# Two-layer graph attention on one core: the mean for rows without neighbours by a matmul that opens each accumulator

### Which function is being tuned?

```python
h  = relu(layernorm(x))
Wh = h @ W
e  = leaky_relu((Wh @ a1)[:, None] + (Wh @ a2)[None, :], 0.2)
e  = where(adj == 0, -1e9, e)          # layer 1: -9e15
attention = softmax(e, axis=-1)
x  = x + attention @ Wh                # layer 1: x + elu(attention @ Wh)
```

### Which lines change?

A matmul with 64 contraction rows now opens each of the four accumulators of each chunk. Its weights, tiny_r, are 2^-95 in rows 0 and 32 and zero elsewhere; its data, mean_r, holds the mean of Wh rounded to the matmul's type in row 0, with 1 in the column of the denominator, and what the rounding left out in row 32, with 0 in that column. The values v (and with them the denominator's own column) are raised by a factor of exp(40). The comparison, the predicated copy and two waits go; the reciprocal moves from step 3 to step 2 of the finishing. VectorE makes the rest of the mean once for each phase.

```diff
-                if q == 1:
+                if q == 2:
                     dve.wait_ge(acc_kept, 4 * k + 4)
-                    nc.vector.tensor_scalar(alone[:], acc_sb[:, :, F + 1], 0.0, None,
-                                            ALU.is_equal).then_inc(fix_steps, 1)
-                if q == 2:
-                    nc.vector.copy_predicated(
-                        acc_sb[:, :, 0:FV], alone[:].unsqueeze(2).broadcast_to([P, TC, FV]),
-                        wh_mean[:, ph.odd, :].unsqueeze(1).broadcast_to([P, TC, FV])).then_inc(fix_steps, 1)
-                if q == 3:
-                    dve.wait_ge(fix_steps, 3 * k + 2)
                     nc.vector.reciprocal(rden[:], acc_sb[:, :, F]).then_inc(fix_steps, 1)
...
+            def mean_rest(n, odd):
+
+                dve.wait_ge(mean_kept, n + 1)
+                nc.vector.scalar_tensor_tensor(
+                    out=mean_r[LOW:LOW + 1, odd, 0:F], in0=ps_h[LOW:LOW + 1, 0, 0:F], scalar=1.0 / N,
+                    in1=mean_r[LOW:LOW + 1, odd, 0:F].bitcast(F32), op0=ALU.mult, op1=ALU.subtract).then_inc(mean_low, 1)
...
                     late, at = before(ph, c)
-                    if late is not None:
-                        chunk_ready(late, at, q)
...
+                        if s == SPREAD_AT + 1:
+                            mean_rest(ph.next.p, ph.next.odd)
...
-                nc.scalar.activation(v_col[:], f2_rel[:], ACT.Exp, scale=SLOPE)
+                nc.scalar.activation(v_col[:], f2_rel[:], ACT.Exp, bias=raise_b[:], scale=SLOPE)
...
-                nc.scalar.activation(wh_mean[:, ph.odd, 0:F], ps_h[:, 0, 0:F], ACT.Copy,
+                nc.scalar.activation(mean_r[:, ph.odd, 0:F], ps_h[0:2 * LOW, 0, 0:F], ACT.Copy,
                                      scale=1.0 / N).then_inc(mean_kept, 1)
...
+                    if s == 0:
+                        pe.wait_ge(mean_low, ph.p + 1)
                 for t in range(TC):
                     if kt == 0:
                         wait(pe, acc_kept, 4 * (NC * ph.p + c) + t - 3)
+                        nc.tensor.matmul(acc[t][:, 0:FW], tiny_r[:], mean_r[:, ph.odd, :], start=True, stop=False)
...
-                    nc.tensor.matmul(acc[t][:, 0:FW], hi, v_hi[:, kt, :], start=(kt == 0), stop=False)
+                    nc.tensor.matmul(acc[t][:, 0:FW], hi, v_hi[:, kt, :], start=False, stop=False)
```

More of the change, by code:

```diff
@@ L32 @@
 FLOOR = -80.0
+RAISE = 40.0
+TINY = 2.0 ** -95
+LOW = 32
 class Phase:
@@ L104, in gat_kernel @@
         hmean_b = sb("hmean_b", [P, K2, P])
-        wh_mean = sb("wh_mean", [P, 2, FV])
+        mean_r = sb("mean_r", [2 * LOW, 2, FW], F32R)
+        tiny_r = sb("tiny_r", [2 * LOW, P], F32R)
+        raise_b = sb("raise_b", [P, 1])
         acc_sb = sb("acc_sb", [P, TC, FW])
@@ L127, in gat_kernel @@
         beta_c = sb("beta_c", [P, T])
-        alone = sb("alone", [P, TC], U8)
         rden = sb("rden", [P, TC])
@@ L168, in gat_kernel @@
         mean_kept = sem("mean_kept")
+        mean_low = sem("mean_low")
         beta_stored = sem("beta_stored")
@@ L322, in _ @@
             nc.gpsimd.memset(zero[:], 0.0)
+            nc.gpsimd.memset(raise_b[:], RAISE)
             nc.gpsimd.memset(ident_f[:], 0.0).then_inc(consts_made, 1)
@@ L462, in chunk_end @@
                     if q == 4:
-                        dve.wait_ge(fix_steps, 3 * k + 3)
+                        dve.wait_ge(fix_steps, k + 1)
                         dve.wait_ge(res_loaded[c], 16 * (ph.graph + 1))
@@ L528, in weight_columns @@
                             dve.wait_ge(wcat_made, 4 * n + 2 * k + i + 1)
-                nc.vector.memset(v_hi[:, :, F + 1:F + 2].bitcast(F32), 1.0)
+                nc.vector.memset(v_hi[:, :, F + 1:F + 2].bitcast(F32), 0.0)
                 nc.vector.memset(v_lo[:, :, F + 1:F + 2].bitcast(F32), 0.0)
-                nc.vector.memset(wh_mean[:, :, F:F + 1], 1.0).then_inc(vconst_made, 1)
+                nc.vector.memset(tiny_r[:].bitcast(F32), 0.0)
+                nc.vector.memset(mean_r[:, :, F:FW].bitcast(F32), 0.0).then_inc(vconst_made, 1)
                 dve.wait_ge(vconst_made, 1)
+                for row in (0, LOW):
+                    nc.vector.memset(tiny_r[row:row + 1, :].bitcast(F32), TINY)
+                nc.vector.memset(mean_r[0:1, :, F:F + 1].bitcast(F32), 1.0).then_inc(vconst_made, 1)
             first = opening()[0]
@@ L546, in _ @@
             arguments(0)
+            mean_rest(0, 0)
             for m in range(STEPS - REST_AT):
@@ L553, in _ @@
             for q in range(NQ):
-                chunk_ready(last, NC - 1, q)
                 chunk_end(last, NC - 1, q)
@@ L646, in elu @@
                 j = 16 * ph.graph + 4 * c
-                act.wait_ge(fix_steps, 3 * k + 3)
+                act.wait_ge(fix_steps, k + 1)
                 for t in (q - 3, q - 2):
@@ L708, in tile_turn @@
                 if t == 0:
-                    wait(pe, mean_kept, n)
+                    wait(pe, mean_low, n)
                 for k in range(K2):
@@ L794, in _ @@
             pe.wait_ge(wcat_made, 8)
-            pe.wait_ge(vconst_made, 1)
+            pe.wait_ge(vconst_made, 2)
             maximum_turn(0)
```

### What does the profiler show before the change?

The page is one execution under the profiler, slowest core; times in us unless marked ns, Lnnn a source line. Parts: engine busy times, 40 slices in busy tenths (PEclk is TensorE's granted clock), DMA queues, the critical chain, the costliest instruction groups (busy, mean ns, idle before and its releaser), DMA issues.

```text
span 2032.0 us, 44116 instructions
## 1 busy us (share of the span) xinstructions
PE 1844.5 (91%) x13952; PEld 1770.4 (87%) x13952; DVE 1723.9 (85%) x2883; ACT 1259.1 (62%) x3057; POOL 637.7 (31%) x1066
## 2 busy tenths in 40 slices
PE   3279999999998999899998999989999899999997
PEld 2279999999998999888998989979899898999997
DVE  1078989989897998789987898878989789898997
ACT  2355666667575665667655676556856567566754
POOL 2142342505243150432405234142432415244000
PEclk8689999999999999999998999989999899999999
DMA  7850101453024510326012440124401254000100
GB/s 107 110 105 12 64 1 38 66 75 76 1 52 65 89 49 17 59 43 115 22 33 46 57 98 23 34 47 58 105 12 42 45 67 101 2 22 11 43 22 32
DMA packets 63026, 104.84 MB, mean 52 GB/s; under 512 B 4416, under 2 KB 54336, under 8 KB 58688
## 3 DMA queue, kind: packets, MB, share of 16 engines
q0 software_dynamic: 4608, 33.56, 16.6%
q1 hardware_dynamic: 58176, 68.30, 10.5%
HBM read 185.60 MB, written 16.91 MB: 100 GB/s over the span
## 4 chain that ended last, share of the span: by engine, by line
PE 66%; DVE 14%; DMA 8%; issue 7%; ACT 2%; POOL 1%; DVEq 1%; SPq 0%; ACTq 0%; POOLq 0%
PE acc L761 18%; PE acc L763 18%; PE acc L762 18%; PE ps_w L723 10%; DVE g_lo L389 6%; DMA x_in<-in_x 6%; DVE g_full L374 5%; PE ps_h L711 2%; ACT g_hi L623 1%; DMA beta_b<-beta_rows 1%; DMA g_full<-in_L_gnn_a 1%; DVE expy L476 1%; DVE stat L401 1%; DVE v_lo L432 1%; DMA beta_rows<-beta_r 0%
## 5 line engine op out<-in xcount | busy, mean ns | idle before, releaser
L761 PE MATMUL acc<-v_hi,g_hi 128*128 128x258 f32 x4096 | 1214.8, 297 | 124.7 <-DVE g_lo L389 111.4
L763 PE MATMUL acc<-v_hi,g_lo 128*128 128x258 f32 x4096 | 1168.0, 285 | 0.0
L762 PE MATMUL acc<-v_lo,g_hi 128*128 128x258 f32 x4096 | 1166.3, 285 | 0.0
L623 ACT ACTIVATE g_hi<-g_full 128x1024 fp32r<-128x1024 f32 x512 | 541.9, 1058 | 658.6 <-PE acc L763 564.8
L761 PEld LDWEIGHTS acc<-v_hi,g_hi 128*128 128x128 f32 x4096 | 784.3, 191 | 150.6 <-DVE g_lo L389 101.9
L374 DVE SCALAR_TENSOR_TENSOR g_full<-beta_b,r_col,adj_t 128x512 f32<-128x512 f32 x1024 | 738.7, 743 | 105.6 <-DMA x_in<-in_x 54.9
L762 PEld LDWEIGHTS acc<-v_lo,g_hi 128*128 128x128 f32 x4096 | 785.7, 192 | 2.2
L763 PEld LDWEIGHTS acc<-v_hi,g_lo 128*128 128x128 f32 x4096 | 783.8, 191 | 0.0
L389 DVE TENSOR_TENSOR g_lo<-g_full,g_hi 128x1024 fp32r<-128x1024 f32 x512 | 625.0, 1221 | 102.3 <-ACT g_hi L623 95.9
L334 POOL TENSOR_TENSOR vareps<-moment,eps 128x1 f32<-128x1 f32 x256 | 120.7, 472 | 939.6 <-DVE moment L407 933.3
L723 PE MATMUL ps_w<-wcat,hcol 128*128 128x258 f32 x960 | 249.0, 381 | 0.0
(11 more groups left out here) (60 smaller groups left out, 1155.4 us busy)
## 6 DMA issues: line engine op xcount, KB each, us to landing
adj_t<-in_adj POOLq DMA_DIRECT2D x32, 1024.0 KB, 14.1
x_in<-in_x SPq DMA_DIRECT2D x128, 128.0 KB, 2.6
xres<-in_x SPq DMA_DIRECT2D x32, 512.0 KB, 9.8
out_x<-xres SPq DMA_DIRECT2D x32, 512.0 KB, 3.0
beta_b<-beta_rows SPq DMA_DIRECT2D x16, 768.0 KB, 4.6
beta_b<-beta_rows SPq DMA_DIRECT2D x16, 256.0 KB, 3.9
wcat<-in_L_gnn_W SPq DMA_DIRECT2D x2, 256.0 KB, 13.3
g_full<-in_L_gnn_a SPq DMA_DIRECT2D x2, 256.0 KB, 14.1
```

The lines of the kernel that those rows point to most:

```text
L623: nc.scalar.activation(g_hi[:, s % GS, :, :], g_full[:, s % GS, :, :], ACT.Copy).then_inc(g_hi_made, 1)
L761: nc.tensor.matmul(acc[t][:, 0:FW], hi, v_hi[:, kt, :], start=(kt == 0), stop=False)
L762: nc.tensor.matmul(acc[t][:, 0:FW], hi, v_lo[:, kt, :], start=False, stop=False)
L763: ins = nc.tensor.matmul(acc[t][:, 0:FW], lo, v_hi[:, kt, :], start=False, stop=(kt == T - 1))
```

### How fast was the old version?

| what | before |
|---|---|
| time, median of 3 (lowest to highest) | 2033.93 us (2032.92 to 2033.95) |
| profiled execution: its time, its span | 2034.09 us, 2032.0 us |
| TensorE busy | 1844.5 us, 91% of the span, 13952 matmuls |
| VectorE busy | 1723.9 us, 85% |
| ScalarE busy | 1259.1 us, 62% |
| TensorE waiting at L761 for g_lo of VectorE | 111.4 us in 70 waits |
| chain that ended last | TensorE 66%, VectorE 14%, DMA 8%, issue 7% |
| g_full product (L374), 128x512 | 743 ns each, 1024 times |
| g_lo subtraction (L389), 128x1024 | 1221 ns each, 512 times |

### What was expected?

TensorE was taken to bound the middle of phases, VectorE phase changes and the last phase. Costs of 32 us against 23 us saved gave 9 us slower: 2043 us, between 2027 and 2064; slower by over 0.2% had chance 0.58.

### Did it help?

Slower: a run takes 5.5% more time than it did.

The kernel with the change takes 2144.12 us (median of 4 runs, 2142.61 to 2147.22) against 2033.43 us before: the ratio is 1.055, 95% interval 1.0532 to 1.0568. It is 111 us slower, where 9 us were forecast.

A forecast was written before the change was run, and what follows sets the result against it.

The forecast's parts named there:

- TensorE leads in the middle of a phase, VectorE around the change of phase: Mid-phase, TensorE sets the pace from 716.65 to about 788 us; VectorE does around phase changes and in the last phase.
- 256 openings at the steady distance cost 25 us, the first chunks' partly hidden: Added matmuls: 15 x 12 x 0.12 us is 22 us where TensorE leads; first chunks' openings, mostly hidden, 3 us.
- A 64-row opening may not follow at the full pace, 3 us allowed: A 64-row opening between full 128-row matmuls might start late; no profile row prices it, 3 us in the likeliest case.
- Taking 93 us from VectorE shortens the kernel by 23 us: Removed comparisons and copies count only in VectorE's stretches: 18 us around phase changes, 3 last phase, 1.5 tail, about 23.
- The subtraction for the mean's rest costs 4 us: VectorE's subtraction at the end of each phase: an estimated 0.37 us each, 4 us on the path.

### Why was the prediction wrong?

The main cause of the measured time is the number of contraction rows of the opening. With the opening widened from 64 to 128 rows, the added rows of its weights zero, and no instruction more, the kernel took 2046.82 us instead of 2144.12 us: 97 us of the loss stand on that alone. Each edge, where a matmul of 64 rows stands next to one of 128 rows, breaks TensorE's overlap. In the trace of the change the 64-row weights start to load 0.33 us after the load before, and the next product starts 0.31 us after the opening, where the steady distance is 0.12 us; an opening and its three products take 0.86 us instead of 0.48 us, 256 times. With the four 64-row matmuls of a chunk back to back, so that there is one pair of edges for four, the kernel took 2068.47 us; spread out in the middle of the chunk, away from the wait and the start of the accumulator, 2137.9 us. That 256 x 0.38 us give the same 97 us is partly luck, as openings behind a wait are partly hidden and those at the lower clock cost more (0.50 us from one to its product, not 0.31); spread out, the matmuls cost 116 us against none, where 256 x 0.51 us are 131 us. The granted clock is not the cause, since its mean over the profiled execution was 0.968 with the matmuls spread out and with none; with the change it was 0.956, with 128 rows 0.963, and what this difference adds to the 97 us is not separated. The Trainium skill, TensorEngine Tiling (Array Packing), Key Properties, says that a change of the tiling mode drains TensorE. The trace agrees, if a 64-row matmul is such a mode: 0.21 us into it and 0.31 us out of it, 0.12 us in the steady stretch. What in the engine holds the next weights back, no run here shows.

Point by point:

- *TensorE leads in the middle of a phase, VectorE around the change of phase.* Right: the chain of before lies on TensorE from 716.65 us to 798.05 us (the forecast read about 788 us, which its sum does not use), and the 256 openings, widened to 128 rows, cost 25 of the 31 us that 256 x 0.12 us make.
- *256 openings at the steady distance cost 25 us, the first chunks' partly hidden.* Right: with openings of 128 rows the kernel took 25 us longer than with none (2046.82 against 2021.44 us).
- *A 64-row opening may not follow at the full pace, 3 us allowed.* This is the step that failed. The forecast saw that no row prices it and took almost nothing; the runs show 97 us in its place, from the edges. A delay of 0.1 us for each of 256 openings, 26 us, would already have carried the forecast of 2043 us out of its range, which ended at 2064 us: the term without a price should have set that end.
- *Taking 93 us from VectorE shortens the kernel by 23 us.* Mis-sized as a net sum: with the matmuls left out it is 11 us (2021.44 against 2032.33 us). In the profiled executions it is 22 us from the preparation of the fourth phase (at 434.46 us before) to the end; ahead of that the kernel without the matmuls falls 11.5 us behind. There VectorE waits 8.2 us instead of 2.4 us for a tile of x that lands late, and TensorE, idle for 6.0 us by it, then runs at a granted clock of 0.50 for some 5 us, an estimated 2.4 us (24 matmuls took 5.33 us, where 24 x 0.12 us are 2.9 us). The forecast had no term for either. Each of the kernels without the copies has this wait, 7.8 to 8.5 us. The tile's load began 1.47 us after a load of adjacency and took 12.1 us; before, it began 0.17 us after and took 2.3 us. That the load of adjacency delays it is argued from such times, not shown, and the other 3.3 us stay open.
- *The subtraction for the mean's rest costs 4 us.* Wrong: left out, together with TensorE's wait for it, it leaves the time the same (2022.36 against 2021.44 us), though it takes 0.42 us each time.

The sum of the runs, which share their terms and so must close: 25 us for 256 matmuls at the steady distance and 97 us for the edges, less 11 us gained from VectorE, is 111 us.

### What carries over to other kernels?

Here a small matmul put between full ones was priced by its edges, not by its size. Where its contraction is shorter, it is worth a trial to pad its weights with zero rows to that of its neighbours, or to put several such matmuls together: the padding was worth 97 us of 2144 us and needed no instruction more, the grouping 76 us. Even so the change doesn't pay in this kernel: 93 us taken from VectorE, which leads only around the changes of phase and in the last phase, were worth 11 us, and 256 matmuls on TensorE, which leads elsewhere, cost 25 us even at the steady distance. And a change of some microseconds can shift when one load starts beside another, so look for what moved before a net gain is put down to one cause.

### What did the runs show of the hardware?

- In a group of four 64-row matmuls the second starts 0.22 us after the first, the third and fourth follow at 0.12 us each, like 128-row ones in a steady stretch; one pair of edges to 64 rows and back costs about 0.38 us more than a matmul that keeps the rows (0.86 against 0.48 us from one opening to the next).
- A tile load of 128 KB that began 1.5 us after a load of 1 MB took 12.1 us, where the median of its kind in that stretch was 3.2 us, and VectorE waited 8.2 us for it; one that began 0.17 us after such a load took 2.3 us, and five later in that trace that began 0.33 to 0.36 us after took 13.4 to 14.5 us.
- Behind 6.0 us without a matmul, TensorE's granted clock was 0.50 (1.2 GHz) for some 5 us, and its matmuls started 0.21 to 0.22 us apart instead of 0.12.
